# Attention: the values of a key tile are issued ahead of the last maxima matmul of the same key tile

### What is the reference?

```python
q = (x @ Wq.T + bq).reshape(b, l, H, HD).transpose(0, 2, 1, 3)   # H = 16, HD = 8
k = (x @ Wk.T + bk).reshape(b, l, H, HD).transpose(0, 2, 1, 3)
v = (x @ Wv.T + bv).reshape(b, l, H, HD).transpose(0, 2, 1, 3)
q = _apply_rope(q, cos, sin)
k = _apply_rope(k, cos, sin)
scores = jnp.einsum('bhsd,bhed->bhse', q, k) * scale
attn = jax.nn.softmax(scores, axis=-1)
out = jnp.einsum('bhse,bhed->bhsd', attn, v)
```

### What does the change do?

In the second half of each key tile, `lower()`, the fourth maxima matmul, is no longer issued straight behind the scores but behind `values(...)`, and ahead of the matmul for the shift row where there is one. The three other maxima matmuls, and all other engines' programs, stay as they are.

```diff
                             scores(u, kt, hf, n % 2, 1, 0).then_inc(s2_ps, 1)
-                            lower()
+                            if hf == 0:
+                                lower()
                         if kt:
                             values(h, u, kt - 1, following)
                         elif h:
                             values(h - 1, (u - 1) % UN, KT - 1, True)
+                        lower()
                         if following and kt in ROWS_AFTER:
```

### What did one profiled run look like?

One profiled execution on the slowest core, in us unless ns is written; L12 is line 12 of the kernel. 1 busy time (PEld: TensorE's weight loads), 2 busy tenths in 40 slices (PEclk: granted clock), 3 DMA queues, 4 the chain that ended last, 5 costly groups with the idle time before them and its releaser, 6 DMA issues.

```text
span 1300.9 us, 20700 instructions
## 1 busy us (share of the span) xinstructions
PE 1144.6 (88%) x7696; PEld 538.6 (41%) x7700; DVE 958.8 (74%) x1563; ACT 737.9 (57%) x1054; POOL 313.1 (24%) x306
## 2 busy tenths in 40 slices
PE   7656777887986999999999999999999999678885
PEld 5322236786863223333333333323333321367785
DVE  2599976462058899999999999999999990352223
ACT  3743322464453037777777777777777779331222
POOL 0089840477535000000000000000000000105772
PEclk8989998898987569999999999999999999887998
DMA  2056502486533300011100111001101000015885
GB/s 98 27 183 202 191 3 81 128 253 210 171 126 109 98 1 19 14 31 31 31 23 10 31 32 31 26 7 31 32 31 31 2 4 3 3 58 170 261 255 176
DMA packets 59619, 104.88 MB, mean 81 GB/s; under 512 B 10256, under 2 KB 24336, under 8 KB 59136
## 3 DMA queue, kind: packets, MB, share of 16 engines
q1 hardware_dynamic: 54176, 91.96, 22.5%
q0 software_dynamic: 4992, 10.23, 2.9%
q10 hardware_dynamic: 352, 1.38, 0.3%
HBM read 90.55 MB, written 12.68 MB: 79 GB/s over the span
## 4 chain that ended last, share of the span: by engine, by line
PE 64%; DVE 13%; DMA 7%; issue 7%; POOL 5%; ACT 3%; SPq 1%; DVEq 0%; POOLq 0%; ACTq 0%
PE psum L793 18%; PE psum L784 16%; PE psum L771 13%; DMA x_got<-xtok_dram,get_row 5%; DVE tile_max L1761 3%; PE psum L897 2%; POOL y_dram L1341 2%; PE psum L908 2%; PE psum L639 2%; PE psum L617 2%; DVE ssm_h L1485 1%; PE psum L767 1%; PE psum L630 1%; ACT probs L1116 1%; POOL x_got L1334 1%
## 5 line engine op out<-in xcount | busy, mean ns | idle before, releaser
L1761 DVE TENSOR_REDUCE tile_max<-psum 128x1 f32<-128x512 f32 x1024 | 637.2, 684 | 15.5 <-PE psum L767 9.1
L1116 ACT ACTIVATE probs<-psum 128x1024 f32<-128x1024 f32 x512 | 496.4, 1021 | 137.5 <-PE psum L784 136.4
L771 PE MATMUL psum<-k_stack,q_stack 64*128 64x512 bf16 x1014 | 357.4, 398 | 1.9 <-DVE tile_max L1761 1.7
L784 PE MATMUL psum<-q_stack,k_stack 64*128 64x512 bf16 x1024 | 285.2, 381 | 1.3 <-ACT probs L1116 0.7
L793 PE MATMUL psum<-probs,v_head 128*32 128x512 f32 x2048 | 272.8, 605 | 0.6 <-ACT probs L1116 0.6
L771 PEld LDWEIGHTS psum<-k_stack,q_stack 64*128 64x128 bf16 x1014 | 92.4, 94 | 304.5 <-DVE tile_max L1761 258.3
L1308 POOL TENSOR_TENSOR max_parts<-row_max,no_shift 128x8 bf16<-128x8 f32 x32 | 6.4, 201 | 636.0 <-DVE row_max L1754 636.0
L784 PE MATMUL psum<-q_stack,k_ext 64*128 64x512 bf16 x512 | 145.7, 380 | 0.0
L784 PE MATMUL psum<-q_stack,ln_xc 64*128 64x512 bf16 x512 | 136.8, 376 | 0.0
L1334 POOL DMA_INDIRECT x_got<-xtok_dram,get_row x78 | 79.5, 1019 | 111.4 <-issue 61.6
L784 PEld LDWEIGHTS psum<-q_stack,k_stack 64*128 64x128 bf16 x1024 | 70.2, 93 | 50.8 <-ACT probs L1116 27.7
(11 more groups left out here) (261 smaller groups left out, 1153.3 us busy)
## 6 DMA issues: line engine op xcount, KB each, us to landing
w1r<-w SPq DMA_DIRECT2D x78, 256.0 KB
w2r<-w SPq DMA_DIRECT2D x78, 256.0 KB
ssm_b<-bc_dram SPq DMA_DIRECT2D x32, 512.0 KB, 3.9
k_stack<-k_dram SPq DMA_DIRECT2D x60, 96.0 KB
y_in<-y_dram SPq DMA_DIRECT2D x16, 256.0 KB, 4.8
q_stack<-q_dram SPq DMA_DIRECT2D x32, 96.0 KB
bc_p<-bc_dram SPq DMA_DIRECT2D x5, 512.0 KB, 5.1
xtok_dram<-x_tok SPq DMA_DIRECT2D x8, 256.0 KB, 2.3
```

The costliest lines, as they stand in the source:

```text
L771: mm(bank, q_stack[side_rows(side), u, 0, at:at + 128], k_stack[side_rows(side), u, c * C:(c + 1) * C], start=True, stop=True).then_inc(s1 ...
L784: return mm(psum[:, 2 * slot + side, :], k[side_rows(side), kt * 128:(kt + 1) * 128], q_stack[side_rows(side), u, part, at:at + C], start= ...
L1116: f(probs[:, kt % 4, hf * HALF:(hf + 1) * HALF], banks(2 * slot, 2), ACT.Exp, scale=SCALE).then_inc(p_ready, 1)
L1761: v.tensor_reduce(tile_max[:, qt, c:c + 1], psum[:, bank, :], AX.X, ALU.max).then_inc(s1_read, 1)
```

### How long did it take before?

| | |
|---|---|
| median of 3 runs | 1307.6 us (1304.71 to 1315.42) |
| profiled execution | 1302.78 us, its span 1300.9 us |
| TensorE busy | 1144.6 us, 88% |
| VectorE busy | 958.8 us, 74% |
| ScalarE busy | 737.9 us, 57% |
| maxima reductions on VectorE, line 1761 | 1024, 637.2 us busy |
| maxima matmuls on TensorE, line 771 | 1014 recorded, 357.4 us busy |
| scores matmuls, line 784 | 1024 + 512 + 512 recorded in three forms, 285.2 + 145.7 + 136.8 us busy |
| values matmuls, line 793 | 2048, 272.8 us busy |

### What was predicted before the run?

The prediction took a loop through TensorE and VectorE's read of the fourth maxima matmul as the bound: 1.17 + 0.75 + 1.00 = 2.92 us per key tile. 208 x 0.43 + 28 x 0.29 = 98 us gave about 1405; predicted 1403 us, range 1378 to 1417.

### What happened to the run time?

The kernel now needs 7.2% more time.

| | before | after |
|---|---|---|
| median (10 runs each) | 1307.78 us (1297.9 to 1316.28) | 1402.88 us (1393.97 to 1412.61) |
| ratio to before | | 1.0721, 95% interval 1.067 to 1.0771 |
| span of the profiled execution | 1300.9 us | 1402.8 us |
| TensorE busy | 1144.6 us | 1220.9 us |
| VectorE busy | 958.8 us | 959.4 us |

The kernel is 95.1 us slower. The ratio leaves out one run of the kernel after, 1412.61 us, that counts as slow.

A forecast was written before the change was run, and what follows sets the result against it.

The forecast's parts named there:

- the sum behind the forecast: Over the key tiles of the attention stage: 208 x 0.43 + 28 x 0.29 = 98 us lost, so about 1405 us.
- the wait: In each key tile the third maxima matmul stands 0.65 us behind the fourth, but its bank is free only after 1.17 us.
- The size of one key tile: In the attention loop after the change: 1.17 + 0.75 + 1.00 = 2.92 us, 0.43 us longer than before.
- The hand-over: In the key tile, from the fourth maxima matmul until its bank is read: 1.17 us, if it costs what the first's does.
- The tiles with a shift row: In 28 key tiles the row already delays the first maxima matmul and covers part: about 0.29 us lost each.
- The loop of the kernel before: Key tile before: first maxima matmul, its read, fourth, values, next first: 2.49 us; TensorE loses only about 0.08 us.
- VectorE's load: In a key tile after the change VectorE's four reductions need about 2.42 us, so VectorE falls idle.
- The way to the other side: At the third maxima matmul the wait is already covered; tile 2.42 us, 17 us less, 1291 us; over 1% faster: 0.03.

### Why was the prediction right?

The forecast was 1403 us, in a range of 1378 to 1417 us; the kernel took 1402.88 us. That the two agree to 0.1 us is luck: the sum behind the forecast gave 1405 us, its parts were off by some 3 us, and the ten runs spread over 19 us. What the runs bear out is the wait and its size in a key tile.

- **The cause.** The four maxima matmuls of a key tile (A, B, C, D in the order of their banks) are each written by TensorE and reduced by VectorE. Their three PSUM banks are used in turn, so the third maxima matmul of a key tile (C) needs the bank of the fourth one of the tile before (D). The change moves D from ahead of the values matmuls to behind them, so that C comes only some 0.65 us behind D in TensorE's stream, while its bank is free 1.17 us behind D. TensorE stands there for 0.5 us, and nothing behind C in its stream, the scores of the second half and the values, starts in the meantime. Before the change it lost only about 0.08 us per key tile, at D, so 0.43 us are lost anew. This is shown by two runs from opposite sides. With C issued behind those scores, and D left where the change put it, the kernel took 1314.84 us, 0.46% more than before the change, and the key tile 2.49 us as before. With D's reduction alone cut in half, the kernel took 1343.26 us, and the key tile went from 2.91 to 2.65 us, the 0.26 us by which the bank came free earlier.
- **The size of one key tile was right.** The forecast was 1.17 us from D to C, 0.75 us from C to the values and 1.00 us of values, 2.92 us. The trace has D at 819.38, C at about 820.54, values at 821.29, the next ones 2.91 us behind the last. The hand-over that was measured on A in the kernel before held for D unchanged, since VectorE takes up either as soon as it lands.
- **The tiles with a shift row were mis-sized.** In these a small extra matmul stands behind the values. The forecast was a loss of 0.29 us in each of 28 of them, 8.1 us. There are 29 (the fifteenth head has one more), and in the kernel after each takes 2.92 us. But in the kernel before only 11 took 2.63 us, and 18 took 2.76 us. So 11 lost 0.29 us and 18 lost 0.16 us, 6.1 us together. Here are the starts of the values of one of each kind in the kernel before, and then of one in the kernel after:

```profile
611.23 1.07 PE L793 MATMUL psum<-probs,v_head 128*32 128x512 f32 x8
613.99 1.07 PE L793 MATMUL psum<-probs,v_head 128*32 128x512 f32 x8
...
788.40 1.06 PE L793 MATMUL psum<-probs,v_head 128*32 128x512 f32 x8
791.03 1.07 PE L793 MATMUL psum<-probs,v_head 128*32 128x512 f32 x8
```

```profile
830.06 1.07 PE L793 MATMUL psum<-probs,v_head 128*32 128x512 f32 x8
832.98 1.07 PE L793 MATMUL psum<-probs,v_head 128*32 128x512 f32 x8
```

  The 11 stand behind a key tile that was itself longer before, 2.61 us (785.79 to 788.40): in it VectorE makes another reduction of 0.19 us (line 1754, at 787.24) between those of the maxima. Such a tile lost 0.31 us instead of 0.43 us, another 1.3 us less than the forecast in all.
- **The sum is 3 us too large.** It was 98 us; the medians differ by 95.1 us, and the stage from first to last values matmul by 729.7 - 635.4 = 94.3 us (477.2 to 1112.6 in the kernel before). What the item above tells makes 3.3 us of it. The first two key tiles of the first head make another 0.9 us: their exponentials follow each other by 1.28 us in both kernels, so they don't lose the 0.43 us. Against that, three key tiles lost 0.60 us instead of 0.43 us (from 3.04 to 3.64 us); the cause of that stays open.
- **The loop of the kernel before was right.** It was taken to be A, its reduction, D, values, next A, with TensorE's own stream some 0.08 us shorter. With A's reduction alone cut in half in the kernel before, the key tile went from 2.49 to 2.39 us and D no longer waited; the kernel took 1283.98 us.
- **VectorE's load was not the limit afterwards.** With the reduction of the first maxima matmul (A) cut in half instead of D's, the same work is left out, and the stage took 729.1 us against 729.7 us, where D's cut took it to 673.2 us.
- **The way to the other side did not come about.** It was that the kernel gets faster, to 1291 us, because VectorE takes up D at once and C's wait is covered. VectorE was prompt: it waited 0.43 us per tile for D and took it up at once. But matmul, reduction and hand-over are 1.17 us in a row, and TensorE has only 0.65 us of other work between D and C.
- **One expectation for the experiments failed,** that for the kernel with C issued behind the scores of the second half: about 1335 us were expected, 1314.84 us measured. It added a seventh slot of 0.215 us for a matmul without a partner on the other half of the rows. The key tile took 2.49 us, not 2.62 us.

### What carries over to other kernels?

In a ring of buffers between two engines, what counts is not how early or late an instruction stands in its own tile but how much work its engine has between an entry and the one that reuses its bank, for the closest pair: with three banks, move one matmul, and the distance of another pair shrinks. Compare the shortest such distance (0.65 us here) with the full round of write, read and hand-over (1.17 us here), and, if it is shorter, put the waiting instruction behind the work that does not need it. When both engines look 99% busy, cut one reduction in half and then another: the one that moves the time is in the loop.

### What did the runs show of the hardware?

The two halves of TensorE's rows did not keep to one order of starts. In the kernel with the third maxima matmul issued behind the scores, the program has, behind the second maxima matmul (on half 1 of the rows), four scores on halves 1, 0, 1, 0 and then the third maxima matmul on half 0. The timeline of TensorE shows one score starting at 782.25 together with the second maxima matmul. Matmuls on one half start about 0.21 us or more apart in the timelines above, so that score is the second in the program, ahead of the first. The last of the four in the program, the one that counts up a semaphore, starts at 782.47, and the third at 782.68. So half 0 runs one matmul ahead of half 1, and the odd number of matmuls costs no slot: the key tile takes 2.49 us, not 2.62 us. The Trainium skill, TensorE: Matmul & The Clock Gate, section The mechanism, says that matmuls start strictly in program order; the starts recorded here differ from that for matmuls on different halves, and the measurement decides. A matmul that waits for a semaphore is another matter: in the kernel after, nothing behind the waiting one started before it, on either half.

A reduction of 512 columns from PSUM took 681 ns as recorded, but reductions that follow each other without a gap are spaced by about 0.60 us: four cover 2.48 us, and 2.48 - 0.68 = 1.80 us, a third of it each. Half the columns were worth 0.26 us, the four of a key tile then covering 2.22 us.
